# Recurrence of a gated recurrent layer with three-slot rows, folded biases and a state formed in place

## The diff under test

Rows of r and z have three slots: their hidden bias is added to the input's bias ahead of the recurrence. The state row has three slots: candidate times 2^15, minus the old scaled state (written by GpSimd), times (1 - z), plus the old scaled state; its full scan writes into its own input tile, which so holds the scaled state. The two sigmoids of z give 1 - z and change places; the two waits ahead of the state's scan change places; the copy that places a token's inputs becomes two.

```diff
-h_factors, h_terms, h_parts, h_full = [128, SEQ, 4]
+h_factors, h_terms, h_parts         = [128, SEQ, 3]
+RZ_SLOT = 3; RZ_X = 2; H_CAND, H_BACK, H_NEW = range(3); P_LOW, P_HIGH = 1, 2
 ...
-        rz_factors = sb("rz_factors", [128, SEQ, SLOT])
+        rz_factors = sb("rz_factors", [128, SEQ, RZ_SLOT])
 ...
             for t in range(T):
                 pool.wait_ge(s["h_new"], t + 1)
-                pool.tensor_copy(h_terms[:, :, H_DIFF], h_full[:, :, H_NEW]).then_inc(s["h_kept"], 1)
-                pool.tensor_copy(hist[:, :, t], h_full[:, :, H_NEW]).then_inc(s["h_kept"], 1)
+                pool.tensor_scalar(h_terms[:, :, H_BACK], h_terms[:, :, H_NEW], -1.0, None, ALU.mult).then_inc(s["h_kept"], 1)
+                pool.tensor_scalar(hist[:, :, t], h_terms[:, :, H_NEW], 1.0 / H_SCALE, None, ALU.mult).then_inc(s["h_kept"], 1)
 ...
+                dve.wait_ge(s["z_gate"], t + 1)
                 if t:
                     dve.wait_ge(s["h_kept"], 2 * t)
-
-                dve.wait_ge(s["z_gate"], t + 1)
                 dve.tensor_tensor_scan(row(h_parts[:, :, :]), row(h_factors[:, :, :]), row(h_terms[:, :, :]), 0.0, ALU.mult, ALU.add
                     ).then_inc(s["h_high"], 1)
-                dve.tensor_tensor_scan(row(h_full[:, :, :]), row(h_factors[:, :, :]), row(h_terms[:, :, :]), 0.0, ALU.mult, ALU.add
+                dve.tensor_tensor_scan(row(h_terms[:, :, :]), row(h_factors[:, :, :]), row(h_terms[:, :, :]), 0.0, ALU.mult, ALU.add
                     ).then_inc(s["h_new"], 1)
                 dve.wait_ge(s["h_new"], t + 1)
-                dve.tensor_tensor(h_parts[:, :, H_NEW], h_full[:, :, H_SCALED], h_parts[:, :, H_SCALED], ALU.subtract
+                dve.tensor_tensor(h_parts[:, :, P_LOW], h_terms[:, :, H_NEW], h_parts[:, :, P_HIGH], ALU.subtract
                     ).then_inc(s["h_low"], 1)
 ...
             def place_x(t):
 
                 first = 3 * (t % 2)
-                act.activation(ps[:, first:first + 3, 0:SEQ * SLOT].rearrange("p g (c q) -> p g c q", q=SLOT)[:, :, :, S_X],
-                               xg[:, :, t, :], ACT.Copy).then_inc(s["x_placed"], 1)
+                act.activation(ps[:, first:first + 2, 0:SEQ * RZ_SLOT].rearrange("p g (c q) -> p g c q", q=RZ_SLOT)[:, :, :, RZ_X],
+                               xg[:, R_GATE:Z_GATE + 1, t, :], ACT.Copy).then_inc(s["x_placed"], 1)
+                act.activation(gate_slots(t, N_GATE)[:, :, S_X], xg[:, N_GATE, t, :], ACT.Copy).then_inc(s["x_placed"], 1)
 ...
                 act.wait_ge(s["n_sum"], t + 1)
-                act.activation(h_terms[:, :, H_CAND:H_NEW + 1:H_NEW - H_CAND],
-                               gate_sums(t, N_GATE)[:, :, S_X].unsqueeze(2).broadcast_to([128, SEQ, 2]), ACT.Tanh)
+                act.activation(h_terms[:, :, H_CAND], gate_sums(t, N_GATE)[:, :, S_X], ACT.Tanh)
+                act.wait_ge(s["z_sum"], t + 1)
+                act.activation(h_factors[:, 0:Z_SUMMED * B, H_NEW], gate_sums(t, Z_GATE)[:, 0:Z_SUMMED * B, RZ_X], ACT.Sigmoid,
+                               scale=-1.0)
                 act.wait_ge(s["z_last_done"], t + 1)
-                act.activation(h_factors[:, Z_LAST, H_NEW], z_last_sums(t), ACT.Sigmoid, scale=unscale[:, 0:1])
-                act.wait_ge(s["z_sum"], t + 1)
-                act.activation(h_factors[:, 0:Z_SUMMED * B, H_NEW], gate_sums(t, Z_GATE)[:, 0:Z_SUMMED * B, S_X], ACT.Sigmoid
+                act.activation(h_factors[:, Z_LAST, H_NEW], z_last_sums(t), ACT.Sigmoid, scale=minus_unscale[:, 0:1]
                     ).then_inc(s["z_gate"], 1)
```

More of the change, by code:

```diff
@@ L53 @@
 S_LOW, S_HIGH, S_BIAS, S_X = range(SLOT)
+RZ_SLOT = 3
+RZ_X = 2
 Z_SUMMED = KC - 1
 Z_LAST = slice(Z_SUMMED * B, SEQ)
-H_CAND, H_DIFF, H_NEW, H_SCALED = range(4)
+H_SLOTS = 3
+H_CAND, H_BACK, H_NEW = range(H_SLOTS)
+P_LOW, P_HIGH = 1, 2
 W_TOP = 2.0 ** 14
@@ L146, in build @@
         unscale = sb("unscale", [128, 1])
-        rz_factors = sb("rz_factors", [128, SEQ, SLOT])
+        rz_factors = sb("rz_factors", [128, SEQ, RZ_SLOT])
         n_factors = sb("n_factors", [128, SEQ, SLOT])
-        z_bias = sb("z_bias", [128, 1])
+        rz_bias = sb("rz_bias", [128, 2 * KC])
+        minus_unscale = sb("minus_unscale", [128, 1])
         z_diag = sb("z_diag", [128, 128], BF16)
@@ L152, in build @@
         z_rest = sb("z_rest", [128, FIRST_TOKENS, B])
[L153 to L156, removed]
+        h_factors = sb("h_factors", [128, SEQ, H_SLOTS])
+        h_terms = sb("h_terms", [128, SEQ, H_SLOTS])
+        h_parts = sb("h_parts", [128, SEQ, H_SLOTS], F16)
         x_sb = sb("x_sb", [128, SEQ, T])
@@ L227, in build @@
             "xproj_done", "xproj_used", "factors_ready", "biases_loaded", "bias_in", "x_placed",
-            "z_bias_ready", "z_diag_ready", "z_input_step",
+            "rz_bias_ready", "z_diag_ready", "z_input_step",
             "r_done", "z_done", "z_last_done", "n_done", "r_sum", "z_sum", "n_sum", "r_gate", "z_gate",
@@ L245, in gate_slots @@
         def gate_slots(t, gate, at=0):
-            return ps[:, 3 * (t % 2) + gate, at:at + SEQ * SLOT].rearrange("p (c q) -> p c q", q=SLOT)
+            width = SLOT if gate == N_GATE else RZ_SLOT
+            return ps[:, 3 * (t % 2) + gate, at:at + SEQ * width].rearrange("p (c q) -> p c q", q=width)
         def z_last_sums(t):
@@ L280, in build @@
         block = ctx.enter_context(nc.Block())
-        PARAM_LOADS, LATE_LOADS, FACTOR_STEPS, AVG_STEPS = 6, 8, 19, 10
+        PARAM_LOADS, LATE_LOADS, FACTOR_STEPS, AVG_STEPS = 6, 8, 17, 10
         @block.sync
@@ L372, in _ @@
             pool.wait_ge(s["biases_loaded"], 32)
-            pool.tensor_tensor(z_bias[:, :], bx_sb[:, Z_TILE:Z_TILE + 1], bh_sb[:, Z_TILE:Z_TILE + 1], ALU.add).then_inc(s["z_bias_ready"], 1)
+            pool.tensor_tensor(rz_bias[:, :], bx_sb[:, 0:2 * KC], bh_sb[:, 0:2 * KC], ALU.add).then_inc(s["rz_bias_ready"], 1)
             pool.wait_ge(s["gavg_step"], 4)
@@ L530, in _ @@
             FACTORS = 0
-            for tile, factors in ((rz_factors, (0.0, 1.0, 1.0, 1.0)), (n_factors, (0.0, 1.0, 1.0, 0.0)),
-                                  (h_factors, (0.0, -1.0, 0.0, H_SCALE)), (h_terms, (0.0, 0.0, 0.0, 0.0))):
+            for tile, factors in ((rz_factors, (0.0, 1.0, 1.0)), (n_factors, (0.0, 1.0, 1.0, 0.0)),
+                                  (h_factors, (0.0, H_SCALE, 0.0)), (h_terms, (0.0, 0.0, 0.0))):
                 for q, factor in enumerate(factors):
@@ L537, in _ @@
             FACTORS += 1
-            assert FACTORS + 2 == FACTOR_STEPS
+            assert FACTORS + 3 == FACTOR_STEPS
             dve.memset(bc_w[:, :, :, :, :], 0.0).then_inc(s["bcw_step"], 1)
@@ L611, in _ @@
             dve.tensor_scalar(w_scale[:, :], w_scale[:, :], W_TOP, None, ALU.mult).then_inc(s["wscale_step"], 1)
-            dve.wait_ge(s["factors_ready"], FACTORS)
-            for tile in (rz_factors, n_factors):
-                dve.tensor_scalar(tile[:, :, S_BIAS], tile[:, :, S_BIAS], unscale[:, 0:1], None, ALU.mult
+            dve.tensor_scalar(minus_unscale[:, :], unscale[:, :], -1.0, None, ALU.mult).then_inc(s["factors_ready"], 1)
+            dve.wait_ge(s["factors_ready"], FACTORS + 1)
+            for tile, slot in ((rz_factors, RZ_X), (n_factors, S_BIAS)):
+                dve.tensor_scalar(tile[:, :, slot], tile[:, :, slot], unscale[:, 0:1], None, ALU.mult
                     ).then_inc(s["factors_ready"], 1)
@@ L625, in _ @@
             dve.wait_ge(s["factors_ready"], FACTOR_STEPS)
-            dve.wait_ge(s["bias_in"], 2 * len(GATES))
+            dve.wait_ge(s["bias_in"], 2)
             def add_y(chunk, oc):
@@ L871, in _ @@
             for parity in range(2):
[L872 to L875, removed]
+                act.activation(gate_slots(parity, N_GATE)[:, :, S_BIAS].rearrange("p (k b) -> p k b", k=KC),
+                               bh_sb[:, N_GATE * KC:(N_GATE + 1) * KC].unsqueeze(2).broadcast_to([128, KC, B]), ACT.Copy
+                               ).then_inc(s["bias_in"], 1)
             act.wait_ge(s["params_in"], 16 * PARAM_LOADS)
@@ L898, in keep_xproj @@
                                ps[:, bank, 0:B * (t1 - t0)].rearrange("p (b t) -> p b t", b=B), ACT.Identity,
-                               bias=z_bias[:, :] if g * KC + m == Z_TILE else bx_sb[:, g * KC + m:g * KC + m + 1]
+                               bias=(bx_sb if g == N_GATE else rz_bias)[:, g * KC + m:g * KC + m + 1]
                                ).then_inc(s["xproj_used"], 1)
@@ L904, in place_x @@
                 first = 3 * (t % 2)
-                act.activation(ps[:, first:first + 3, 0:SEQ * SLOT].rearrange("p g (c q) -> p g c q", q=SLOT)[:, :, :, S_X],
-                               xg[:, :, t, :], ACT.Copy).then_inc(s["x_placed"], 1)
-            act.wait_ge(s["z_bias_ready"], 1)
+                act.activation(ps[:, first:first + 2, 0:SEQ * RZ_SLOT].rearrange("p g (c q) -> p g c q", q=RZ_SLOT)[:, :, :, RZ_X],
```

(27 more changed lines are left out.)

## What the kernel has to compute

```python
def step(h, xz):                      # 196 steps, one per token; B = 4 images a core, 384 channels
    h_zrn = h @ Wh.T + bh
    x_z, x_r, x_n = jnp.split(xz, 3, axis=-1)      # xz = seq @ Wx.T + bx
    h_z, h_r, h_n = jnp.split(h_zrn, 3, axis=-1)
    z = jax.nn.sigmoid(x_z + h_z)
    r = jax.nn.sigmoid(x_r + h_r)
    ncand = jnp.tanh(x_n + r * h_n)
    h_new = (1.0 - z) * ncand + z * h
    return (h_new, h_new)
...
x = x + _L0_conv_ref(_gn(x), ...)     # the recurrence above, then @ Wp
x = x + _L1_conv_ref(_gn(x), ...)     # a selective-scan stage, not touched
```

## Baseline

| | before |
|---|---|
| time, median of 3 runs | 886.09 us (885.75 to 886.75) |
| profiled execution: its span (slowest core) | 884.6 us |
| span of the 8 cores | 881.4 to 884.6 us |
| TensorE busy | 765.4 us, 87% |
| VectorE busy | 578.6 us, 65% |
| ScalarE busy | 386.1 us, 44% |
| granted TensorE clock, 100 to 200 and 300 to 400 us | 0.50 of full |
| TensorE busy, 300 to 400 us | 98.03 of 100 us |

### One profiled run, no edit

One profiled execution on the slowest core, in us unless ns is written; L12 is line 12 of the kernel. 1 busy time (PEld: TensorE's weight loads), 2 busy tenths in 40 slices (PEclk: granted clock), 3 DMA queues, 4 the chain that ended last, 5 costly groups with the idle time before them and its releaser, 6 DMA issues.

```text
span 884.6 us, 31576 instructions; the slowest of 8 cores (881.4 to 884.6 us)
## 1 busy us (share of the span) xinstructions
PE 765.4 (87%) x13480; PEld 623.2 (70%) x13480; DVE 578.6 (65%) x1697; ACT 386.1 (44%) x1459; POOL 328.4 (37%) x594
## 2 busy tenths in 40 slices
PE   0799999999999999999999997867777778878687
PEld 0788888888888888888887886534454555654456
DVE  5455544544444444444445554679999999999992
ACT  2433333333333333333332222266766767776562
POOL 2575411111111111111111110158776876876740
PEclk9955555555555555555555555879999999999999
DMA  8100000000000000000000000087444534544300
GB/s 261 45 4 3 3 3 3 4 3 3 4 3 4 3 4 3 3 4 3 3 3 4 3 3 2 2 215 221 153 121 153 159 96 153 148 131 145 74 28 27
DMA packets 8305, 48.90 MB, mean 55 GB/s; under 512 B 2052, under 2 KB 3556, under 8 KB 5092
## 3 DMA queue, kind: packets, MB, share of 16 engines
q1 hardware_dynamic: 7268, 46.56, 17.9%
q10 hardware_dynamic: 896, 0.33, 0.1%
HBM read 45.27 MB, written 1.61 MB: 53 GB/s over the span
## 4 chain that ended last, share of the span: by engine, by line
PE 58%; DVE 22%; issue 13%; ACT 5%; DMA 1%; POOL 1%; SPq 0%; DVEq 0%; POOLq 0%; ACTq 0%
PE ps L1231 17%; PE ps L1238 15%; PE ps L1213 11%; DVE arena L817 9%; DVE arena L820 9%; PE ps L1256 5%; PE ps L1272 4%; PE ps L1250 3%; DMA arena<-wh 1%; PE ps L1319 1%; ACT ps L1049 1%; DVE ps L647 1%; DVE arena L788 1%; DVE arena L829 1%; ACT h_terms L920 1%
## 5 line engine op out<-in xcount | busy, mean ns | idle before, releaser
L1231 PE MATMUL ps<-h_parts,wh_parts 128*128 128x4 f16 x4704 | 212.2, 169 | 6.1
L1238 PE MATMUL ps<-h_parts,wh_parts 128*128 128x8 f16 x4704 | 200.0, 168 | 0.1
L444 POOL COPY h_terms<-h_full 128x12 f32<-128x12 f32 x196 | 42.1, 215 | 404.7 <-DVE h_full L689 404.7
L1231 PEld LDWEIGHTS ps<-h_parts,wh_parts 128*128 128x128 f16 x4704 | 171.0, 104 | 20.6 <-DVE h_parts L687 1.3
L1238 PEld LDWEIGHTS ps<-h_parts,wh_parts 128*128 128x128 f16 x4704 | 170.8, 104 | 0.2 <-DVE h_parts L692 0.2
L647 DVE TENSOR_TENSOR_SCAN ps<-rz_factors,ps 128x48 f32<-128x48 f32 (+1 forms) x392 | 96.0, 245 | 103.4 <-PE ps L1238 103.0
L917 ACT ACTIVATE n_factors<-ps 128x12 f32<-128x12 f32 x196 | 37.7, 192 | 256.1 <-DVE ps L647 256.1
L1390 PE MATMUL ps<-arena,ident 128*128 128x196 f32 (+1 forms) x512 | 147.7, 422 | 0.6 <-DVE arena L829 0.6
L1213 PE MATMUL ps<-arena,wx_sb 128*128 128x108 f32 (+1 forms) x378 | 131.4, 462 | 2.5 <-POOL arena L383 1.5
L687 DVE TENSOR_TENSOR_SCAN h_parts<-h_factors,h_terms 128x48 f16<-128x48 f32 x196 | 51.2, 261 | 87.9 <-ACT h_factors L925 87.9
L1049 ACT ACTIVATE ps<-arena,abias,a 128x390 f32<-128x390 f32 x128 | 86.2, 677 | 50.9 <-DVE arena L820 27.2
(11 more groups left out here) (211 smaller groups left out, 1047.7 us busy)
## 6 DMA issues: line engine op xcount, KB each, us to landing
wx_sb<-b_by_state SPq DMA_DIRECT2D x8, 1568.0 KB, 8.6
wh_parts<-b_by_state SPq DMA_DIRECT2D x8, 1568.0 KB, 7.6
arena<-b_by_image SPq DMA_DIRECT2D x16, 784.0 KB, 10.5
wx_sb<-wx SPq DMA_DIRECT2D x3, 576.0 KB, 16.3
arena<-wh SPq DMA_DIRECT2D x3, 576.0 KB, 13.7
x_sb<-x_seq SPq DMA_DIRECT2D x3, 392.0 KB, 6.4
out<-xhat SPq DMA_DIRECT2D x1, 588.0 KB, 3.4
out<-xhat SPq DMA_DIRECT2D x3, 196.0 KB, 1.9
```

The source lines that it names most:

```text
L1231: pe.matmul(gate_slots(t, gate)[:, m * B:(m + 1) * B, S_HIGH], wh_parts[:, 1, gate, k, m * 128:(m + 1) * 128], h_parts[:, k * B:(k + 1) * ...
L1238: mm = pe.matmul(gate_slots(t, gate)[:, m * B:(m + 1) * B, S_LOW:S_HIGH + 1], wh_parts[:, 0, gate, k, m * 128:(m + 1) * 128], h_parts[:, k ...
```

## Timing with the edit

The kernel now needs 2.3% less time.

| | before | after |
|---|---|---|
| time, median | 886.42 us (4 runs beside the changed kernel's) | 864.62 us (864.17 to 867.5, 4 runs) |
| ratio to before | | 0.9766, 95% interval 0.9754 to 0.9777 |
| profiled execution: its span | 884.6 us | 862.8 us |
| a step beside an input projection, median | 2.522 us | 2.413 us |
| a step beside an output projection, first nine and second nine of the 27 | 3.094 and 2.773 us | 3.093 and 2.773 us |

The kernel is faster by 21.8 us. All of it lies in the recurrence: from the first to the last start of the state's scan it was 503.1 us (41.1 to 544.2 us of the span) and is 481.4 us, on the slowest core of each. The stretches before and behind it changed by 0.5 us each, in opposite directions.

What follows compares the result with a forecast made beforehand. A loop through three engines was taken to bound steps beside an input projection; 0.054, 0.01 and 0.015 us made 0.08 us a step, over about 168 steps 13 us: 886.1 to 873.0 us, between 865.0 and 881.0.

Steps and rivals of the forecast that it cites:

- A loop through three engines sets the pace: Steps beside an input projection: scans, sigmoids, tanh and weight loads across three engines set the pace, though TensorE is 98% busy.
- Two state scans in a row: Ahead of the subtraction that releases the high weights: 12 fewer elements save 27 ns a scan, about 0.054 us a step.
- The scan of r saves 0.027 us that is mostly lost: Middle of the step: shorter scan of r saves 0.027 us, mostly lost; 0.01 us counted for this part.
- the sums of z: Reason given for losing most of r's saving: they come from TensorE at an unchanged distance; the last sigmoid is also slower.
- With the waits exchanged: Between last sigmoid's end and the state's scan: 0.015 us of the 0.10 us gap expected back.
- The 27 steps beside an output projection gain nothing: These steps are paced by the output projection's 1.65 us of matmul, so they were expected to gain nothing.
- No change outside, and every step beside an input projection alike: About 168 steps were counted at 0.08 us each, 13 us, with no change outside.
- The second copy of a token's inputs costs nothing: Second input copy was expected to end just ahead of the state's scan result and cost nothing.

## Afterwards

### Why the direction was right and the size too small

The change made the kernel faster by 21.8 us, 886.4 to 864.6 us, where 13 us, to 873.0, was forecast, between 865.0 and 881.0. The measured time lies at the lower end of that range: 0.4 us below it as it stands, and 0.4 us above it when its ratio, 0.9766, is applied to the 886.09 us that the forecast began with. The main cause of the measured outcome is the exchange of the two waits ahead of the state's scan: alone, it takes the kernel before to 874.4 us (11.25 us less). The second cause is the shorter state scans: with them at 48 elements again the changed kernel took 873.1 us (8.5 us more). A third part, about 3 us, came from a pause of VectorE that moved out of the way: with two memsets more ahead of the recurrence it came back, and the kernel took 867.9 us. That part is luck, as no one had counted VectorE's instructions for it.

- **A loop through three engines sets the pace, not TensorE's 98% of busy time: right.** TensorE was busy for 98.03 of the 100 us from 300 to 400 us and is now for 99.17, and a step that took 2.522 us takes 2.413 with the same matmuls at the same granted clock, 0.50, which is the 1.2 GHz level. TensorE had had room for more, and the handovers between the engines were what was shortened.
- **Two state scans in a row with 36 elements in place of 48, 27 ns less each, 0.054 us a step: right.** Measured 0.052 us from the first scan's start to the load of the high weights, and 8.5 us when it was taken back.
- **The scan of r saves 0.027 us that is mostly lost, so that 0.01 us is left of it and the new order of the sigmoids: a little too much.** With the scan of r at 48 elements again the kernel took 864.61 us against 864.62: nothing at all is left of it. The reason given was the sums of z; the loss comes earlier, since the scan of n is held by its own products from TensorE, 106 ns behind the modelled end of the last one with the short scan of r and with the long one. The sigmoid order was no help: with the old one the kernel took 862.2 us, 2.4 us less. This part of the step came to a loss of 0.002 us in place of a gain of 0.01 (453 to 459 ns from tanh to the last sigmoid's end, less 4 ns ahead of the scan of n).
- **With the waits exchanged, 0.015 us of the 0.10 us gap between the last sigmoid and the state's scan comes back: this is the step that failed.** It measured 0.068 us (0.101 to 0.033), in 171 steps 11.6 us, where the forecast had 0.015 x 168 = 2.5 us. The exchange alone gave the kernel before 11.25 us, and taking it back cost the changed kernel 10.9 us. The gap was read rightly, but treated as a cost of the handover from ScalarE that a reorder could only shave. What the runs showed in its place is that a wait which must stand as an instruction of its own adds about 0.07 us when it is the one that comes last. In the traces that is the wait written second: before the change the one on the last sigmoid, after it the one on GpSimd's copies, which by then have long ended.
- **The 27 steps beside an output projection gain nothing: right for 18 of them.** Nine took 3.09 us and nine 2.77 us, before and after. The last nine project only 12 tokens each, took 2.52 us before and gained the 0.11 us as well; that is 1 us of the gain that the forecast missed.
- **No change outside, and every step beside an input projection alike: the first is right, the second wrong by 3 us.** Ahead of the recurrence and behind it 0.5 us moved each way. But every sixteenth step had been 0.32 us longer, which a timeline of two single steps does not show; a list of all steps' starts does. A step has 8 VectorE instructions with its waits, so sixteen have 128. The change has two VectorE instructions fewer ahead of the recurrence, and the pause now falls ahead of the wait behind the scan of z, where the engine waits in any case. The nine late steps returned with the two memsets.
- **The second copy of a token's inputs costs nothing: right.** It ends 0.15 us after the state's scan has started, and the low weights' load follows 0.29 us after that start, as the scan's end allows.

Two small losses weren't foreseen. From the load of the high weights to the scan of r it is 9 ns longer. A matmul of the high products of r, which now writes rows of three slots, has a mean of 175 ns, against 170 into rows of four, and that of z 173 against 168; that of n, whose rows still have four slots, has 168 in both. This points to the row width, but no run changed it alone. And in six early steps GpSimd writes selection matrices, the state's scan there waits for it, 0.53 us now and 0.37 before, and the step follows GpSimd. These steps took 2.62 to 2.64 us before, kept that with the exchange of the waits alone (2.62 to 2.63), and take 2.70 with the change and with the changed kernel's waits put back, so their gain was lost and 0.5 us besides. The rows give the way: GpSimd's two small instructions ahead of the next matrix, now multiplications and no longer copies, take 0.26 us each in place of 0.20 to 0.21, and the matrix starts 0.40 us after the first of them in place of 0.30. Before the change:

```profile
46.68 0.21 POOL L444 COPY h_terms<-h_full 128x12 f32<-128x12 f32 x1 [0.32 <-DVE h_full L689]
...
46.98 2.00 POOL L399 TENSOR_SCALAR_AFFINE_SELECT sel<-sel 96x2048 bf16<-96x2048 bf16 x1
```

And the changed kernel, with the scan ending 0.08 us after GpSimd's matrix:

```profile
43.82 2.01 POOL L404 TENSOR_SCALAR_AFFINE_SELECT sel<-sel 96x2048 bf16<-96x2048 bf16 x1
...
45.38 0.53 DVE L692 TENSOR_TENSOR_SCAN h_parts<-h_factors,h_terms 128x36 f16<-128x36 f32 x1 [0.40 <-ACT h_factors L930]
...
46.12 0.26 POOL L449 TENSOR_SCALAR h_terms<-h_terms 128x12 f32<-128x12 f32 x1 [0.30 <-DVE h_terms L694]
...
46.52 2.00 POOL L404 TENSOR_SCALAR_AFFINE_SELECT sel<-sel 96x2048 bf16<-96x2048 bf16 x1
```

By the Trainium skill's "SBUF — State Buffer", section "SBUF: two separate sides", VectorE and GpSimd share one pair of ports that is locked for a whole instruction, and a VectorE instruction with two inputs from SBUF blocks behind a GpSimd one that reads SBUF. The trace agrees in that a scan of 0.23 us took 0.53 and ended right behind GpSimd's instruction.

### What to carry to other kernels

Where an instruction has two waits, find out which of them becomes an instruction of its own, and see that the one that comes last is the one attached: here the exchange was worth 11 us of 886. Before an instruction on a loop is shortened, ask which other input of its successor arrives at the same moment: the scan of r became 26 ns shorter and the step gained nothing. And list the length of every step of a long loop: a regular odd one can be a pause at a fixed place of an engine's instruction stream, and any change in the number of instructions ahead of the loop moves it, so a gain or loss of that size (3 us here) may have nothing to do with the edit.

### What the runs showed of the hardware

- A wait of its own ahead of a VectorE instruction: 101 ns from the end of ScalarE's sigmoid to the scan's start, against 33 ns with the wait attached; the wait instruction is recorded with 21 ns, and 44 ns pass from its end to the scan's start.
- VectorE paused once in 128 recorded instructions, its waits counted. Ahead of the scan of n this made 0.35 us more of idle time (0.64 against 0.29 us) and 0.32 us more in the step. In the nine pauses from step 27 to step 155 of the kernel before and in those of the changed one, a packet of 8,192 bytes of the profile's instruction queue q14 starts 0.64 to 0.67 us after the start of the late instruction, in all but one (0.98). That the pause belongs to the fetch of instructions is only argued: no run here changed the fetch itself, and this packet starts after the pause is over. The Trainium skill's "Runtime: NRT & Kernel Launch", section "Instruction fetch mechanics", has engines fetch their instructions in blocks of 16 KiB, 256 instructions, with the cost of a boundary mostly hidden. By that page an instruction has 64 bytes, and 128 of them are as many bytes as one q14 packet, an estimate. Here the period was 128 instructions and the cost 0.32 us when it fell on the critical loop, and the measurement decides.
- A scan's length went by its elements: 263 ns with 48, 237 with 36, 227 with 32 and 212 with 24, about 2.1 ns an element between the ends.
